# First layer's experts: row places and weights copied by GpSimd between its scatters, not by ScalarE

## The chip, the cores and the metric

One Trainium2 chip, of which one core runs the kernel. The metric is the device time of one execution in microseconds (us); every time below is one of these or is read from the trace of one profiled execution. Engines are named as the profile does: PE (TensorE) with its weight loads PEld, DVE (VectorE), ACT (ScalarE), POOL (GpSimd) and SP (SyncE, which only issues DMAs here). A queue's own view carries a q (SPq).

## What is computed

A block of two layers over 64 x 64 = 4096 tokens of width 256: cross-attention, a mixture of experts, cross-attention with a mask, a second mixture of experts, each added to its input. The change lies in the first mixture of experts, of which the reference says:

```python
router_logits = x @ gate_w.T
routing = softmax(router_logits)
topw, sel = top_k(routing, 2)                  # 16 experts, 2 per token
topw = topw / sum(topw)
combine = zeros((T, 16)).at[arange(T)[:, None], sel].set(topw)
hmid = silu(einsum('th,eih->tei', x, w1)) * einsum('th,eih->tei', x, w3)
hmid = hmid * combine[:, :, None]              # inner width 64
moe_out = einsum('tei,ehi->th', hmid, w2)
...
return moe_out + shared                        # shared: a gated expert that every token uses
```

## The kernel before

The kernel runs in stages, one after the other on the same engines: attention of the first layer, the shared expert with the routing, the first layer's experts, attention of the second layer with its routing, the second layer's experts, and the final sum. Both layers' experts are the same function `experts` (lines 779 to 1021); the first layer calls it with `bias` None, the second with a bias. All that follows is on the first.

The routing has written, for each expert, the rows of its tokens into a table in memory (`l_rows_in`). A row holds the token's 256 normalised numbers and, behind them, in column DEST the place where the result goes (in `l_by_token`, one place for each of a token's two experts) and in column WEIGHT the routing weight. `experts` takes the table in 80 blocks of 128 rows, two blocks (a pair) at a time: 40 pairs, numbered r, q or n. No loop is left at run time; each engine has a list of instructions written out in program order, and semaphores between engines set when each may run. There is no planner.

For each pair, in the order of the data:

- SP loads its two blocks of rows (`load`, L861) into `rows`, a ring of BODY = 6 pairs. From the seventh pair on it first waits for `tails_kept`, that is, for the copies at L925 and L927 of the pair whose place it takes.
- PE transposes the rows (L876) into PSUM, and ACT copies them out (L922, which raises `x_ready`).
- ACT then copies the two columns DEST and WEIGHT of the pair into `dest` and `weight` (L925, L927), rings of TAILS = 16 pairs; the second copy raises `tails_kept`. From the 17th pair on it first waits for the scatter of 16 pairs back (`rows_stored`), whose entry it overwrites. Then it copies the weights of the pair's two experts into `w_now` (L931).
- PE makes the gate and up products (L888). ACT applies SiLU to the one (L939), DVE multiplies it with the other (product, L968).
- PE makes the down product (L899). DVE multiplies it with `weight` into `outs` (`weigh`, L984), a ring of OUTS = 8 pairs. It first waits for the products, for `tails_kept` of the pair and for the scatter of eight pairs back. It raises `y_ready`.
- POOL scatters the two blocks of `outs` to the places in `dest` by indirect DMA (`store`, L1008). It first waits for `y_ready` of the pair and raises the counter `passed`; each scatter adds to `rows_stored`.

The engines work at different pairs at a time. In step r of its list PE makes the transposes of pair r + 2, the gate and up products of r + 1 and the down product of r - 1. ACT, in step r, copies the transposed rows, the two columns and the expert weights of pair r + 2, and applies SiLU for pair r + 1. DVE, in step n, weighs pair n - 2 and multiplies pair n. POOL has nothing in its list but the scatters. PSUM holds two pairs of each kind of product, so that PE waits for the engines that read them: with the transposes for L922, with the products for `a_ready` and with the down products for `y_ready`, each of two pairs back.

The next stage, attention of the second layer, loads from `l_by_token` what the scatters have written, and waits for all of them (`all_stored`).

Of the kernel before, what the change touches and what calls it, by code (L numbers as in the profile page):

```python
# [6 lines left out]
I32 = mybir.dt.int32  # L7
ALU = mybir.AluOpType
ACT = mybir.ActivationFunctionType
# [509 lines left out]
DEST, WEIGHT = H, H + 1  # L519
# [3 lines left out]
class Moe:  # L523
# [5 lines left out]
    def __init__(self, nc, name, experts, top, inner):  # L529
        self.name, self.E, self.K, self.I = name, experts, top, inner  # L530
        self.CAP = T + P
        self.NB = (T * top + experts * (P - 1)) // P + 1
        self.NB += -self.NB % 8
        self.spare = self.NB - T * top // P
        assert self.spare * P <= self.CAP
        rows = experts * self.CAP + self.spare * P
        self.rows_in = nc.dram_tensor(name + "_rows_in", (rows, RW), F32, kind="Internal").ap()

        self.by_token = nc.dram_tensor(name + "_by_token", (DUMP + P, H), F32, kind="Internal").ap()
# [239 lines left out]
def experts(stages, block, nc, sb, m, w_gu, w_down, bias, entered):  # L779
# [7 lines left out]
    BODY, RING, OUTS, TAILS = 6, 4, 8, 16  # L787
    ph = Stage(stages, f"{m.name}_experts")

    rows = ph.sbuf("rows", [P, BODY, 2, RW])  # L790
# [7 lines left out]
    dest = ph.sbuf("dest", [P, TAILS, 2])  # L798
    weight = ph.sbuf("weight", [P, TAILS, 2])
# [5 lines left out]
    rows_loaded = [ph.sem(f"rows_loaded{n}") for n in range(BODY)]  # L805
    rows_stored = [ph.sem(f"rows_stored{n}") for n in range(OUTS)]
    tails_kept = ph.sem("tails_kept")
    x_made, x_ready, w_ready = ph.sem("x_made"), ph.sem("x_ready"), ph.sem("w_ready")
# [6 lines left out]
    NP = NB // 2  # L815

    def done(eng, s, it, r):
        eng.wait_ge(s, it * BODY + (r + 1 + LD))

    def exists(it, r):  # L820
        return not isinstance(it, int) or 0 <= it * BODY + r < NP

    def run(eng, step):

        for r in range(-2, NP + 2):
            step(0, r)
# [7 lines left out]
    def block_experts(engine_type):  # L834
        loaded = {}

        def of_pair(it, r):

            first = r // 2 * 2
            if (str(it), first) not in loaded:  # L840
                _, loaded[str(it), first] = nc.values_load_multi_w_load_instructions(
                    m.block_expert[0:1, bass.ds(it * (2 * BODY) + 2 * first, 4)], (engine_type,), min_val=0,
                    max_val=m.E - 1, skip_runtime_bounds_check_because="block_tables bounds it by the last expert")
            return loaded[str(it), first][2 * (r - first):2 * (r - first) + 2]
        return of_pair

    @block.sync
    def _(sp):
        top = m.E * m.CAP + (m.spare - 1) * P
        entered.tables(sp)  # L850

        def load(r):
            _, at = nc.values_load_multi_w_load_instructions(
                m.block_row[0:1, 2 * r:2 * r + 2], (mybir.EngineType.SP,), min_val=0,
                max_val=top, skip_runtime_bounds_check_because="block_tables makes rows of whole blocks")
            if r == 0:
                sp.wait_ge(opened, 1)
            if r >= BODY:
                sp.wait_ge(tails_kept, r - BODY + 1)
            for b in range(2):  # L860
                sp.dma_start(rows[:, r % BODY, b, :], m.rows_in[bass.ds(at[b], P), :]).then_inc(rows_loaded[r % BODY], 16)  # L861

        for r in range(NP):
            load(r)
# [47 lines left out]
    @block.scalar  # L912
    def _(act):
        act.wait_ge(opened, 1)
        experts_of = block_experts(mybir.EngineType.Activation)

        def step(it, r):
            if exists(it, r + 2):
                q = r + 2
                done(act, x_made, it, q)  # L920
                done(act, gu_made, it, q - 2)
                nc.scalar.activation(rows_t[:, q % 2, :, :, :], ps_x[:, q % 2, :, :, :], ACT.Copy).then_inc(x_ready, 1)  # L922
                if q >= TAILS:
                    act.wait_ge(rows_stored[q % OUTS], 32 * ((q - TAILS) // OUTS + 1))
                nc.scalar.activation(dest[:, q % TAILS, :].bitcast(I32),  # L925
                                     rows[:, q % BODY, :, DEST].bitcast(I32), ACT.Copy)
                nc.scalar.activation(weight[:, q % TAILS, :], rows[:, q % BODY, :, WEIGHT], ACT.Copy).then_inc(tails_kept, 1)  # L927
            if exists(it, r + 2):
                e = experts_of(it, r + 2)
                for b in range(2):  # L930
                    last = nc.scalar.activation(w_now[:, r % 2, b, :, :].rearrange("p k n -> p (k n)"),  # L931
                                                w_gu[:, bass.ds(e[b], 1), :, :].rearrange("p a k n -> p (a k n)"), ACT.Copy)
                last.then_inc(w_ready, 1)
            if exists(it, r + 1):
                q = r + 1
                if bias is None:
                    done(act, gu_made, it, q)
                    done(act, a_ready, it, q - 2)
                    nc.scalar.activation(glu[I:P, q % 2, :, :], ps_gu[0:I, q % 2, 0, :, :], ACT.Silu).then_inc(function_ready, 1)  # L939
                else:  # L940
                    done(act, gate_ready, it, q)
                    done(act, a_ready, it, q - 2)
                    nc.scalar.activation(glu[:, q % 2, :, :], gate[:, q % 2, :, :], ACT.Sigmoid, scale=ALPHA)\
                        .then_inc(function_ready, 1)
        run(act, step)

    @block.vector
# [48 lines left out]
    @block.gpsimd  # L996
    def _(pool):
        for s in dict.fromkeys((x_made, x_ready, w_ready, gu_made, gate_ready, gu_used, function_ready, a_ready, y_made, y_ready)):
            pool.sem_inc(s, LD)
        entered(pool)  # L1000
        pool.sem_inc(opened, 1)

        def store(it, r):
            done(pool, y_ready, it, r)
            pool.sem_inc(passed, 1)
            for b in range(2):
                place = dest[:, r % TAILS, b:b + 1].bitcast(I32)
                pool.indirect_dma_start(m.by_token, bass.IndirectOffsetOnAxis(ap=place, axis=0),  # L1008
                                        outs[:, r % OUTS, b, :], None, bounds_check=T * m.K - 1, oob_is_err=False)\
                    .then_inc(rows_stored[r % OUTS], 16)  # L1010
        for r in range(NP):
            store(0, r)

    def all_stored(eng):
        for n in range(OUTS):
            eng.wait_ge(rows_stored[n], 32 * (NP // OUTS))
# [1210 lines left out]
def build_program(nc, ins, out):  # L2227


    with ExitStack() as ctx:  # L2230
# [41 lines left out]
        with nc.Block() as block:  # L2272
            temporary = Stage(stages, "setup")
            fold = Fold(temporary.part("fold"))
            setup1 = SetupAttention1(temporary.part("setup1"), nc, ins, sb, w1)
            zeroed = zero_operands(temporary, block, nc, sb, w_down0, m0.I)
            constants = Constants(temporary.part("constants"), nc, ins, sb, (m0, m1), zeroed)
            assert temporary.used[0] <= 5600
            setup_attention_weights(fold, block, nc, ins, sb)
            last_residual, finished = attention0(stages, block, kept.used, nc, ins, sb, w_down1, fold, setup1, constants, later,  # L2280
                                                 later_loaded)
            attention_semaphores = len(stages.semaphores)
            entered = shared_expert(stages, block, nc, sb, m0, w0, last_residual, finished, attention_semaphores, ((w_down1[:, :, :], ins["w_down1"]),), later_loaded, written)
            retired = len(stages.semaphores)
            first_stored, first_copied = experts(stages, block, nc, sb, m0, w_gu0, w_down0, None, entered)
            entered = attention1(stages, block, nc, ins, sb, m0, first_stored, first_copied, retired, m1, w1, w_gu1, pieces, later_loaded, written + 16)
            all_stored, _ = experts(stages, block, nc, sb, m1, w_gu1, w_down1, m1.block_bias, entered)
            combine1(stages, block, nc, sb, m1, out, weights, all_stored)
# [55 lines left out]
```

## Time and profile before

| what | value |
|---|---|
| time, median of 3 runs | 1707.98 us (1706.27 to 1710.0) |
| span of the profiled execution | 1756.3 us, 43979 instructions |
| PE busy in the span | 1543.9 us (88%) |
| PE weight loads | 1244.4 us (71%) |
| DVE | 1334.7 us (76%) |
| ACT | 1095.4 us (62%) |
| POOL | 1093.3 us (62%) |
| all L1008 scatters, both layers | 240, busy 244.1 us, idle before them 189.9 us |

The profile comes from one execution of the program, recorded by the hardware profiler. Its time is the span; the times of the runs come from executions without the profiler. Register moves, branches, semaphore instructions and the issuing of DMAs are not counted as busy, and the ends of matmuls are modelled. "Idle before" is the time an engine stood without work ahead of an instruction, and the name behind the arrow is what ended it; "issue" means that nothing the profile shows had to be waited for. The stage of the change lies between about 905 and 1056 us of the span.

### The profile page before, as it was taken

What the parts mean: (1) busy time and instruction counts of PE and PEld (TensorE: products, weight loads), DVE (VectorE), ACT (ScalarE), POOL (GpSimd) and SP (SyncE); (2) the same over time, 40 slices, a digit from 0 to 9 for tenths busy, and PEclk for the clock granted to TensorE, in tenths of its full rate; (3) what the DMA queues carried; (4) which work ended last, traced back from release to release, by engine and by line L of the source; (5) the groups of instructions that cost most, each with busy time, mean ns of one, the idle gap of its engine ahead of it and who ended that gap; (6) DMA issues with size and microseconds to landing.
All of it is one profiled execution on the core that took longest, in us unless ns stands there. A gap on an engine that the chain in (4) does not pass through costs nothing.

```text
span 1756.3 us, 43979 instructions
## 1 busy us (share of the span) xinstructions
PE 1543.9 (88%) x14968; PEld 1244.4 (71%) x14968; DVE 1334.7 (76%) x2901; ACT 1095.4 (62%) x3516; POOL 1093.3 (62%) x1111
## 2 busy tenths in 40 slices
PE   7999999999999999989968777998985179999966
PEld 6888888888888888866647663565654179998955
DVE  6889999989899989876624444788876258887876
ACT  5888888888888888843325544555551056666610
POOL 5676667676766676746735564657777736666642
PEclk9999999999999999989989987999995589999989
DMA  8400000000000000021245435112223955554456
GB/s 240 129 13 20 20 21 20 20 20 17 14 20 20 20 20 20 8 97 71 87 147 171 142 112 168 49 59 82 77 71 114 321 169 162 164 160 144 130 202 277
DMA packets 103082, 167.67 MB, mean 95 GB/s; under 512 B 20223, under 2 KB 75980, under 8 KB 102480
## 3 DMA queue, kind: packets, MB, share of 16 engines
q1 hardware_dynamic: 77136, 105.37, 19.6%
q0 software_dynamic: 22272, 56.15, 8.7%
q10 hardware_dynamic: 3456, 3.34, 0.6%
q8 instruction: 124, 2.03, 0.5%
q14 instruction: 94, 0.77, 0.1%
HBM read 95.31 MB, written 75.76 MB: 97 GB/s over the span
## 4 chain that ended last, share of the span: by engine, by line
PE 66%; issue 10%; DVE 8%; POOL 7%; DMA 2%; SPq 2%; another core or an unknown queue 2%; ACT 1%; ACTq 1%; DVEq 0%; POOLq 0%
PE layers_banks L321 14%; PE layers_banks L292 13%; PE layers_banks L307 9%; PE layers_banks L888 8%; PE layers_banks L899 5%; PE layers_banks L275 3%; PE layers_banks L281 3%; POOL l_rows_in L1180 3%; PE layers_banks L1270 3%; POOL l_by_token L1008 2%; PE layers_banks L876 2%; PE layers_banks L1283 1%; PE layers_banks L2159 1%; DMA l_rows_in<-layers_arena,l_routing_group_slots 1%
## 5 line engine op out<-in xcount | busy, mean ns | idle before, releaser
L466 POOL TENSOR_TENSOR w_down<-w_down,layers_arena 128x1024 f32<-128x1024 f32 x256 | 483.8, 1895 | 233.1 <-DVE layers_arena L420 232.1
L387 ACT ACTIVATE w_down<-layers_banks,layers_arena 128x256 f32<-128x256 f32 x1024 | 469.5, 499 | 2.4 <-DVE layers_arena L414 2.4
L1008 POOL DMA_INDIRECT l_by_token<-layers_arena x240 | 244.1, 1017 | 189.9 <-issue 112.8
L425 DVE COPY w_down<-layers_banks 128x1024 f32<-128x1024 f32 x256 | 312.3, 1220 | 40.9 <-PE layers_banks L307 36.6
L414 DVE TENSOR_REDUCE layers_arena<-layers_banks 128x4 f32<-128x1024 f32 x256 | 309.5, 1209 | 26.8 <-PE layers_banks L292 26.6
L292 PE MATMUL layers_banks<-layers_arena 64*128 64x256 f32 x2048 | 279.7, 385 | 1.8 <-ACT w_down L387 1.1
L321 PE MATMUL layers_banks<-w_down,layers_arena 128*64 128x256 f32 x2048 | 250.5, 386 | 1.6 <-DVE w_down L425 1.3
L387 ACT ACTIVATION_READ_ACCUMULATOR w_down<-layers_banks,layers_arena 128x1 f32 x1024 | 238.1, 233 | 0.0
L888 PE MATMUL layers_banks<-layers_arena 128*128 128x128 f32 x1600 | 206.4, 282 | 26.1 <-ACT layers_arena L931 20.5
L1180 POOL DMA_INDIRECT l_rows_in<-layers_arena,l_routing_group_slots x192 | 191.0, 995 | 57.6 <-issue 45.6
L307 PEld LDWEIGHTS layers_banks<-ident,w_down 64*128 64x128 f32 x4096 | 169.3, 138 | 77.2 <-issue 71.5
L888 PEld LDWEIGHTS layers_banks<-layers_arena 128*128 128x128 f32 x1600 | 194.0, 197 | 31.3 <-issue 31.2
L292 PEld LDWEIGHTS layers_banks<-layers_arena 64*128 64x128 f32 x2048 | 210.2, 189 | 4.2 <-issue 2.0
L307 PE MATMUL layers_banks<-ident,w_down 64*128 64x64 f32 x4096 | 179.6, 225 | 17.3 <-DVE w_down L425 3.4
L321 PEld LDWEIGHTS layers_banks<-w_down,layers_arena 128*64 128x64 f32 x2048 | 142.7, 137 | 62.0 <-DVE w_down L425 1.5
L984 DVE TENSOR_SCALAR layers_arena<-layers_banks,layers_arena 128x256 f32<-128x256 f32 x240 | 104.5, 477 | 69.6 <-PE layers_banks L899 35.6
L922 ACT ACTIVATE layers_arena<-layers_banks 128x512 f32<-128x512 f32 x120 | 70.5, 587 | 97.1 <-PE layers_banks L876 80.5
L351 ACT ACTIVATE layers_arena<-layers_banks 128x512 f32<-128x512 f32 x128 | 75.8, 593 | 83.3 <-PE layers_banks L281 83.3
L931 ACT ACTIVATE layers_arena<-weights 128x512 f32 (+1 forms) x240 | 119.7, 547 | 3.8 <-issue 3.8
L876 PE MATMUL layers_banks<-ident,layers_arena 128*128 128x128 f32 x480 | 75.9, 283 | 43.8 <-DMA layers_arena<-l_rows_in 43.8
L955 DVE TENSOR_SCALAR layers_arena<-layers_banks,l_block_bias 128x128 f32<-128x128 f32 x160 | 48.7, 346 | 86.1 <-PE layers_banks L888 82.2
L876 PEld LDWEIGHTS layers_banks<-ident,layers_arena 128*128 128x128 f32 x480 | 63.0, 148 | 57.6 <-issue 44.6
(227 smaller groups left out, 2567.2 us busy)
## 6 DMA issues: line engine op xcount, KB each, us to landing
layers_arena<-l_rows_in SPq DMA_DIRECT2D x240, 136.0 KB
weights<-l_by_token SPq DMA_DIRECT2D x32, 512.0 KB, 9.5
layers_arena<-in_ctx SPq DMA_DIRECT2D x64, 128.0 KB, 2.8
layers_arena<-l_by_token SPq DMA_DIRECT2D x32, 256.0 KB, 2.7
weights<-in_w_gu SPq DMA_DIRECT2D x16, 512.0 KB
l_rows_in<-zeros SPq DMA_DIRECT2D x1, 4352.0 KB
x_sb<-in_x SPq DMA_DIRECT2D x32, 128.0 KB, 2.5
w_down<-in_w_down SPq DMA_DIRECT2D x1, 4096.0 KB
```

Source lines behind the costliest of these rows:

```text
L292: last = nc.tensor.matmul(ps_s[:, b, 2 * h + qt, :], q_sb[half, p % 2, b, qt * P:(qt + 1) * P], ctx_d[half, p // TILE % 2, b, :], start=Tr ...
L307: last = nc.tensor.transpose(ps_t[:, d, kt, c * S:(c + 1) * S], prob[half, n % 4, c, kt * P:(kt + 1) * P], ident[half, half])
L321: last = nc.tensor.matmul(ps_qo[b * S:(b + 1) * S, 0, 0:A_N], vb[:, p // TILE % 2, kt, b, head * S:(head + 1) * S], prob_t[:, p % 2, b, kt ...
L387: last = nc.scalar.activation(prob[:, n % 4, c, :], ps_s[:, n % 2, c, :], ACT.Exp, bias=negmax[:, n % 2, c:c + 1], accum_out=sums[:, n % 2 ...
L414: nc.vector.tensor_reduce(negmax[:, n % 2, :], ps_s[:, n % 2, :, :], AX.X, ALU.max, negate=True).then_inc(max_ready, 1)
L425: nc.vector.tensor_copy(prob_t[:, n // 2 % 2, n % 2, :, :, :].rearrange("p k c (d s) -> p d (k c) s", d=2), ps_t[:, :, :, :].rearrange("p ...
L466: nc.gpsimd.tensor_tensor(prob[:, n % 4, :, :], prob[:, n % 4, :, :], rsum[:, n % 2, :].unsqueeze(2).to_broadcast([P, 4, A_N]), ALU.mult). ...
L876: last = nc.tensor.transpose(ps_x[:, q % 2, b, kt, :], rows[:, q % BODY, b, kt * P:(kt + 1) * P], sb["ident"][:, :])
L888: last = nc.tensor.matmul(ps_gu[:, q % 2, u, b, :], w_now[:, q % 2, b, kt, u * P:(u + 1) * P], rows_t[:, q % 2, b, kt, :], start=(kt == 0) ...
L931: last = nc.scalar.activation(w_now[:, r % 2, b, :, :].rearrange("p k n -> p (k n)"), w_gu[:, bass.ds(e[b], 1), :, :].rearrange("p a k n - ...
L1008: pool.indirect_dma_start(m.by_token, bass.IndirectOffsetOnAxis(ap=place, axis=0), outs[:, r % OUTS, b, :], None, bounds_check=T * m.K - 1 ...
L1180: pool.indirect_dma_start(m.rows_in, bass.IndirectOffsetOnAxis(ap=self.slots[:, slot, n:n + 1], axis=0), xn[:, j, :], None).then_inc(self. ...
```

## The change

For the first layer alone (`bias is None`), ACT no longer copies the columns DEST and WEIGHT, nor does it wait for the scatter of 16 pairs back. POOL makes the two copies, in a new function `keep_tails(q)`, with the same rings, the same wait and the same semaphore, and waits for the rows of the pair to be loaded. It makes those of the first four pairs ahead of its first scatter, and from then on those of pair r + 4 behind the two scatters of pair r. Ahead of each `store(0, r)`, while r + 4 < 40, it waits until `tails_kept` has reached r + 4, that is, until its own copies so far have ended. SP's load now waits for `x_ready` of the pair whose place it takes, besides `tails_kept`.

```diff
--- before.py
+++ after.py
@@ -857,6 +857,8 @@
                 sp.wait_ge(opened, 1)
             if r >= BODY:
                 sp.wait_ge(tails_kept, r - BODY + 1)
+                if bias is None:
+                    done(sp, x_ready, 0, r - BODY)
             for b in range(2):
                 sp.dma_start(rows[:, r % BODY, b, :], m.rows_in[bass.ds(at[b], P), :]).then_inc(rows_loaded[r % BODY], 16)
 
@@ -920,11 +922,13 @@
                 done(act, x_made, it, q)
                 done(act, gu_made, it, q - 2)
                 nc.scalar.activation(rows_t[:, q % 2, :, :, :], ps_x[:, q % 2, :, :, :], ACT.Copy).then_inc(x_ready, 1)
-                if q >= TAILS:
-                    act.wait_ge(rows_stored[q % OUTS], 32 * ((q - TAILS) // OUTS + 1))
-                nc.scalar.activation(dest[:, q % TAILS, :].bitcast(I32),
-                                     rows[:, q % BODY, :, DEST].bitcast(I32), ACT.Copy)
-                nc.scalar.activation(weight[:, q % TAILS, :], rows[:, q % BODY, :, WEIGHT], ACT.Copy).then_inc(tails_kept, 1)
+                if bias is not None:
+                    if q >= TAILS:
+                        act.wait_ge(rows_stored[q % OUTS], 32 * ((q - TAILS) // OUTS + 1))
+                    nc.scalar.activation(dest[:, q % TAILS, :].bitcast(I32),
+                                         rows[:, q % BODY, :, DEST].bitcast(I32), ACT.Copy)
+                    nc.scalar.activation(weight[:, q % TAILS, :], rows[:, q % BODY, :, WEIGHT], ACT.Copy)\
+                        .then_inc(tails_kept, 1)
             if exists(it, r + 2):
                 e = experts_of(it, r + 2)
                 for b in range(2):
@@ -1008,8 +1012,24 @@
                 pool.indirect_dma_start(m.by_token, bass.IndirectOffsetOnAxis(ap=place, axis=0),
                                         outs[:, r % OUTS, b, :], None, bounds_check=T * m.K - 1, oob_is_err=False)\
                     .then_inc(rows_stored[r % OUTS], 16)
+
+        def keep_tails(q):
+            pool.wait_ge(rows_loaded[q % BODY], 32 * (q // BODY + 1))
+            if q >= TAILS:
+                pool.wait_ge(rows_stored[q % OUTS], 32 * ((q - TAILS) // OUTS + 1))
+            nc.gpsimd.tensor_copy(dest[:, q % TAILS, :].bitcast(I32), rows[:, q % BODY, :, DEST].bitcast(I32))
+            nc.gpsimd.tensor_copy(weight[:, q % TAILS, :], rows[:, q % BODY, :, WEIGHT]).then_inc(tails_kept, 1)
+
+        AHEAD = 4
+        if bias is None:
+            for q in range(AHEAD):
+                keep_tails(q)
         for r in range(NP):
+            if bias is None and r + AHEAD < NP:
+                pool.wait_ge(tails_kept, r + AHEAD)
             store(0, r)
+            if bias is None and r + AHEAD < NP:
+                keep_tails(r + AHEAD)
 
     def all_stored(eng):
         for n in range(OUTS):
```

## Rows read from the trace of the kernel before

**Rows 1.** The page's head: span and instructions.

```profile
span 1756.3 us, 43979 instructions
```

**Rows 2.** Windows: stretch, length, busy us (count) of PE PEld DVE ACT POOL, PEclk, DMA, GB/s.

```profile
20.00:780.00 760.00, 737.14 (x9198) 614.07 (x9195) 680.40 (x914) 646.48 (x2454) 517.50 (x382) 1.00 0.11 33
924.00:1056.00 132.00, 102.25 (x592) 85.86 (x590) 57.80 (x156) 65.69 (x216) 78.91 (x80) 0.91 0.44 138
```

**Rows 3.** The chain that ended last, 1035 to 1065: start us, us, what.

```profile
1049.13 2.10 DMA l_by_token<-layers_arena
...
1057.78 4.41 DMA layers_arena<-l_by_token
```

**Rows 4.** Groups by line and form, 905 to 1060: busy, mean ns, idle before.

```profile
L1008 POOL DMA_INDIRECT l_by_token<-layers_arena x80 | 78.9, 986 | 73.9 <-DVE layers_arena L984 47.8 <-issue 26.2
...
L876 PE MATMUL layers_banks<-ident,layers_arena 128*128 128x128 f32 x160 | 26.9, 295 | 7.8 <-DMA layers_arena<-l_rows_in 7.8
...
L922 ACT ACTIVATE layers_arena<-layers_banks 128x512 f32<-128x512 f32 x40 | 23.9, 597 | 42.5 <-PE layers_banks L876 31.2 <-DMA x_sb<-in_x 7.1 <-issue 3.7
...
L939 ACT ACTIVATE layers_arena<-layers_banks 64x256 f32<-64x256 f32 x40 | 15.1, 376 | 25.6 <-remote 15.2 <-PE layers_banks L888 9.1 <-issue 0.6
...
L925 ACT ACTIVATE layers_arena<-layers_arena 128x2 int32<-128x2 int32 x40 | 7.8, 196 | 0.0
...
L927 ACT ACTIVATE layers_arena<-layers_arena 128x2 f32<-128x2 f32 x40 | 7.8, 194 | 0.0
```

**Rows 5.** Timeline of POOL, 905 to 1070: start us, us, what, idle before and releaser.

```profile
924.29 1.01 POOL L1008 DMA_INDIRECT l_by_token<-layers_arena  x1 [21.86 <-DVE layers_arena L984]
...
930.29 0.98 POOL L1008 DMA_INDIRECT l_by_token<-layers_arena  x1 [1.11 <-issue]
...
937.52 0.98 POOL L1008 DMA_INDIRECT l_by_token<-layers_arena  x1 [2.38 <-issue]
...
968.67 0.98 POOL L1008 DMA_INDIRECT l_by_token<-layers_arena  x1 [2.88 <-DVE layers_arena L984]
...
969.96 0.99 POOL L1008 DMA_INDIRECT l_by_token<-layers_arena  x1 [0.31 <-issue]
...
979.05 0.98 POOL L1008 DMA_INDIRECT l_by_token<-layers_arena  x1 [2.94 <-DVE layers_arena L984]
...
1054.29 0.99 POOL L1008 DMA_INDIRECT l_by_token<-layers_arena  x1 [0.30 <-issue]
```

**Rows 6.** Timeline of all engines, 966 to 980.

```profile
971.04 1.06 PE L888 MATMUL layers_banks<-layers_arena 128*128 128x128 f32 x8
...
971.95 1.13 PE L899 MATMUL layers_banks<-weights,layers_arena 128*128 x4
...
977.26 0.38 ACT L939 ACTIVATE layers_arena<-layers_banks 64x256 f32<-64x256 f32 x1 [2.95 <-remote]
...
977.32 0.88 DVE L984 TENSOR_SCALAR layers_arena<-layers_banks,layers_arena 128x256 f32<-128x256 f32 x2 [5.01 <-PE layers_banks L899]
```

**Rows 7.** Timeline of all engines, 890 to 960: transposes of PE.

```profile
918.91 0.60 PE L876 MATMUL layers_banks<-ident,layers_arena 128*128 128x128 f32 x4
...
922.32 0.60 PE L876 MATMUL layers_banks<-ident,layers_arena 128*128 128x128 f32 x4
...
927.19 0.60 PE L876 MATMUL layers_banks<-ident,layers_arena 128*128 128x128 f32 x4
```

**Rows 8.** Timeline of POOL, 1195.9 to 1202: the next layer's routing.

```profile
1196.07 0.19 POOL L1175 COPY layers_arena<-l_place 128x4 int32<-128x4 int32 x1
...
1196.20 0.19 POOL L1176 COPY layers_arena<-l_weight 128x4 f32<-128x4 f32 x1
...
1196.67 1.06 POOL L1180 DMA_INDIRECT l_rows_in<-layers_arena,l_routing_group_slots  x1 [0.29 <-POOL layers_arena L1176]
...
1200.58 0.96 POOL L1180 DMA_INDIRECT l_rows_in<-layers_arena,l_routing_group_slots  x1 [0.30 <-issue]
...
1201.57 1.05 POOL L1457 TENSOR_TENSOR layers_arena<-layers_arena,minus_half 128x4 f32<-128x4 f32 x1
```

## The prediction

> **What bounds the kernel now.** The profiled execution spans 1756.3 us [rows 1]; the timed median is 1707.98 (1706.27 to 1710.0), 48.3 us less. The change touches one stage, the first layer's experts, 40 pairs of blocks, from the first scatter at 924.29 to the end of the last at 1055.28 [rows 5]. I read the stage first in the chain of waits. Its last part runs through POOL's scatters, then the landing of the last of them, then the loads of the scattered rows by the next stage [rows 3]. So whatever moves the last scatter moves the end.
>
> Then the groups of the stage. POOL's 80 scatters are busy 78.9 us and idle 73.9 before: 21.9 of that is the start, 26.2 is some 0.30 between one and the next, and the remaining 25.9 are waits for DVE's L984 (47.8 less the 21.9), eleven by count in POOL's timeline [rows 4]. So POOL takes 1.29 from one scatter to the next while it has work [rows 5], 2.58 a pair; 40 pairs at that pace take 80 x 0.99 + 79 x 0.30 = 102.5. The stage takes 131.0. The timeline shows how the difference comes: runs of six scatters (three pairs), then 2.4 to 3.0 us of nothing; runs begin at 968.67 and 979.05, 10.4 apart [rows 5], 3.45 a pair.
>
> What ends these waits is odd, and the forecast hangs on it. DVE's L984 at 977.32 waits for the down products, whose matmuls began at 971.95 and by the record ended at 973.08; ACT's L939 at 977.26 waits for the gate products of 971.04, ended at 972.10 [rows 6]. Both start over 4 us late and within 0.06 us of each other, just after POOL's run stopped. PE's results are told late while POOL scatters, and come all at once when it stops. Where they are not held, PE turns a pair in 2.44: transposes began at 922.32 and, two pairs on, at 927.19 [rows 7], before the first run of scatters had lasted long. That is faster than POOL's 2.58.
>
> Are these holds in the timed runs? The profiled execution has 48.3 us that those do not have. From 20 to 780 us PE is busy 737 of 760 at clock 1.00 [rows 2], so little of it can lie there. The 25.9 us of this stage are the largest single block of waits whose cause had already ended. I take the holds as belonging mostly to the profiled execution (some 7 to 3). Without them POOL's own pace bounds the stage.
>
> **The change part by part.** *ACT loses* 80 copies of 196 and 194 ns [rows 4], overlapped, about 0.2 us a pair. ACT is busy 65.7 of 132 us there [rows 2] and waits 42.5 us before L922 and 25.6 before L939, for PE [rows 4]. The saving goes into those waits: 0. Were ACT the bound, it would be 40 x 0.2 = 8 us; ACT's wait for an old scatter (16 pairs back) goes too and is worth nothing, as the scatter of eight pairs back is awaited by DVE anyway.
>
> *SP gains* a wait on the transposed copy, and its wait for the row copies of six pairs back now rests on POOL, which makes them after the scatters of ten pairs back. So a pair's way, from its load through every engine to its own scatter, must fit into ten pairs of POOL's pace, 25.8 us at today's 2.58. The first pair's whole way, with the wait for the stage to open, took no more than the 21.86 that POOL waited for it [rows 5]. 0 us, then. If that cover went, late rows would stand as waits of PE; today these come to 7.8 us in all [rows 4], and I take that as the bound. DVE may lead POOL by four pairs, not eight, as the weights of pair n are copied after scatter n-4; behind a POOL that is the bound this costs nothing either.
>
> *The first four pairs* are copied before the first scatter. The fourth pair's transposes, which need its rows, ran at 918.91 [rows 7]; the first scatter started at 924.29 [rows 5]. 0 us.
>
> *POOL gains* two small copies and two waits in each of the 36 gaps after pairs 0 to 35. The copies of the routing's scatter have almost the same form (128x4 against 128x2): 0.19 each, the second 0.13 behind the first [rows 8]. A POOL operation starts 0.03 after a scatter ends (1201.54 to 1201.57 [rows 8]). So the copies end 0.03 + 0.13 + 0.19 = 0.35 after the pair's second scatter.
>
> What follows is the main term. The next pair now first waits for these very copies (tails_kept at r + 4), ahead of its wait for y_ready. Queued behind that wait on POOL's queue: the wait for y_ready, the count of passed, the move of the offsets and both scatters; behind the scatters wait all of the next stage and, through outs, DVE. How long a scatter takes to start once a wait ends is bounded by two rows. Where the wait stands on the scatter itself, with nothing between, it is 0.28 (copy ended 1196.39, scatter 1196.67 [rows 8]). Where the queue had to pass its wait first, and only then issue, it is 0.85 (L984 ended 977.32 + 0.88 = 978.20, scatter at 979.05 [rows 5, 6]). Today the 0.85 shows only in the eleven waits; with a pair ready, the queue runs ahead while POOL scatters, and 0.30 is left. After the change the wait on the copies cannot be passed ahead, since they run after the scatters. The situation is that of the second row, on the very instruction that is moved behind the wait, so I take 0.85. The gap between pairs is then 0.35 + 0.85 = 1.20 instead of 0.30; at the lower bound 0.35 + 0.28 = 0.63.
>
> The sum of POOL's work: 40 pairs of 2.27 (0.98 + 0.30 + 0.99) = 90.8; 35 gaps of 1.20 = 42.0; one of 0.64 after pair 35, whose follower has no wait; three of 0.30. Together 134.3, or 3.47 a pair, more than PE's 2.44, so POOL bounds it throughout. Without holds the stage today is 102.5 plus the early waits, in which supply was late: 0.8 at 930.29 and 2.1 at 937.52 beyond the usual 0.30 [rows 5], 105.4 in all. Difference **+28.9 us**. Against the profiled execution's own 131.0 the same 134.3 is only +3.3: a profile after should span about 1760 if gaps of 1.20 let PE's results through once a pair, while the timed runs lose 29.
>
> The clock adds nothing: 0.91 is granted over the stage [rows 2], and with POOL as the bound a slower matmul is hidden.
>
> A rule to set against this: ACT, PE and POOL are busy 50, 77 and 60% of the stage [rows 2], so by busy time POOL has 40% to spare, and 36 x 0.32 = 11.5 us of copies would vanish in it, with PE still the bound. The Trainium skill, Perfetto Trace Analysis, section Identifying the Most-Contended Engine, says to take the engine of highest occupancy as the bound, and that occupancy is a fair measure for GPSIMD. By that rule the change gives 0 and 1708. The trace speaks against it here: of every 1.29 us between scatters only 0.99 is told as busy [rows 5].
>
> **The rivals.** (1) *The holds are in the timed runs too.* Then the stage takes 131.0 today and 134.3 after: 1707.98 + 3.3 = 1711.3; with a little of the gap hidden, no change, which is also what busy time would say. For it: nothing in the trace marks the holds as the profile's. Against: the 48.3 us.
> (2) *The queue is quick after its own copies* (gap 0.63), without holds: 90.8 + 36 x 0.63 + 0.9 = 114.4 against 105.4, +9: 1717. For it: [rows 8]. Against: there the wait stands on the scatter, here ahead of four other steps.
> (3) *Faster.* The holds are in the timed runs, the gap is short, and the pause after every pair lets PE's results through, so that the 2.4 to 3.0 us waits go: 114.4 against 131.0, -16.6: 1691. For it: results came through about 1 us after each run stopped. It decides where the gap is under 1.1 us: (131.0 - 90.8 - 1.5) / 35.
>
> **How the numbers follow.** Forecast (gap 1.20, no holds) 0.55: 1707.98 + 28.9 = 1736.9, own range 1728 to 1742. Rival 1, 0.20, at 1711; rival 2, 0.13, at 1717; rival 3, 0.12, at 1691. The range runs from 1707 to 1742 and leaves out rival 3 and what lies above the forecast. A measurement of this kernel can tell about 0.2% (3.4 us) from no change. Faster by more is rival 3, 0.12; within it most of rival 1, 0.16; slower is the rest, 0.72.
>
> **What would show it.** In the profile after: scatters in pairs, not in sixes; 1.1 to 1.25 us from the end of a pair's second scatter to the next pair's first, with two copies of some 0.19 in its first third; 3.4 to 3.5 from pair to pair; DVE's L984 no longer bunched in threes. Gaps of 0.6 would show rivals 2 or 3. A profile span some 3 us longer beside a time some 29 longer would show that the holds are the profile's; both some 3 longer, rival 1. PE waiting for loaded rows in the middle of the stage, or DVE for the weights, would make the forecast wrong in a way that I have costed at 0.

## The result, and the profile after

The changed kernel takes 1743.5 us (median of 4 runs, 1740.49 to 1745.08) against 1708.99 for the kernel before on the same chip (1706.27 to 1713.61). The medians, of four runs each, stand 34.5 us apart. The ratio on record for these runs is lower than that of the medians (1.0202): 1.0189, with a 95% interval of 1.0175 to 1.0204, which of 1708.99 is 32.3 us (29.9 to 34.9). The forecast was 1736.9, +28.9 on a median of 1707.98 (ratio 1.0169), and its range ended at 1742 (1.0199), which the median passes narrowly and the ratio on record does not reach. The way, the stage and the mechanism were as forecast; the loss was larger by 3.4 us by the ratio, by 5.6 by the medians.

The page's head, and the windows of the stage in the columns of [rows 2]:

```profile
span 1741.9 us, 44037 instructions
...
924.00:1056.00 132.00, 97.02 (x592) 79.22 (x591) 58.06 (x156) 59.61 (x146) 87.04 (x149) 0.97 0.45 139
```

The span is now 1.9 us below the time of the same execution (1743.77), which is one of the four timed ones; the section on the profile before has the times from executions without the profiler, which does not hold here. The span of [rows 1] stood 48.3 above the times; that is taken up with the first experiment.

The timeline of POOL from 905 to 1075, to be read beside [rows 5]: start, duration, what, and the idle time before it with its releaser.

```profile
924.53 1.00 POOL L1012 DMA_INDIRECT l_by_token<-layers_arena  x1 [7.46 <-DVE layers_arena L988]
925.84 0.99 POOL L1012 DMA_INDIRECT l_by_token<-layers_arena  x1 [0.30 <-issue]
926.80 0.23 POOL L1020 COPY layers_arena<-layers_arena 128x2 int32<-128x2 int32 x1
926.92 0.22 POOL L1021 COPY layers_arena<-layers_arena 128x2 f32<-128x2 f32 x1
928.02 0.98 POOL L1012 DMA_INDIRECT l_by_token<-layers_arena  x1 [0.88 <-POOL layers_arena L1021]
...
1049.56 0.98 POOL L1012 DMA_INDIRECT l_by_token<-layers_arena  x1 [0.16 <-issue]
...
1058.58 0.98 POOL L1012 DMA_INDIRECT l_by_token<-layers_arena  x1 [0.30 <-issue]
```

Scatters come in pairs. From the end of a pair's second scatter (925.84 + 0.99 = 926.83) to the next pair's first (928.02) it is 1.19: the copies end at 927.14, 0.31 after the scatter, and then POOL stands for 0.88. 33 of the 35 gaps are 1.19 to 1.21, two are 1.5. Behind pair 35, whose follower has no wait, the same two copies leave a gap of 0.48 (the scatter at 1049.56 starts 0.16 after them). From the first scatter to the end of the last the stage takes 1059.56 - 924.53 = 135.0 us; the forecast was 134.3.

The chain of waits through one pause (start, length, what; POOLq is the queue) takes the 0.88 apart:

```profile
950.12 0.98 POOL l_by_token L1012
951.11 0.20 POOL layers_arena L1020
951.31 0.12 POOL layers_arena L1021
951.43 0.02 issue
951.46 0.04 POOLq L1009
951.50 0.07 issue
951.56 0.03 POOLq L1012
951.59 0.49 issue
952.08 0.03 POOLq L1012
952.11 0.20 issue
952.30 0.98 POOL l_by_token L1012
```

The queue passes its wait at 951.46, counts `passed` and moves the bound of the first scatter into a register from 951.56 to 951.59. The bound of the second is moved 0.49 after that, at 952.08; I read the 0.49 as the handing over of the first scatter, which stands between the two moves. The first scatter starts 0.20 after the second move.

The groups by line and form, 905 to 1070, beside [rows 4]: busy, mean ns, idle before and what ended it.

```profile
L1012 POOL DMA_INDIRECT l_by_token<-layers_arena x80 | 78.7, 984 | 52.5 <-POOL layers_arena L1021 27.4 <-issue 13.5 <-DVE layers_arena L988 11.6
...
L878 PE MATMUL layers_banks<-ident,layers_arena 128*128 128x128 f32 x160 | 25.6, 285 | 9.5 <-DMA layers_arena<-l_rows_in 9.5
L924 ACT ACTIVATE layers_arena<-layers_banks 128x512 f32<-128x512 f32 x40 | 23.9, 596 | 48.0 <-PE layers_banks L878 47.8
...
L1020 POOL COPY layers_arena<-layers_arena 128x2 int32<-128x2 int32 x40 | 8.6, 216 | 12.1 <-DMA layers_arena<-l_rows_in 12.1
L1021 POOL COPY layers_arena<-layers_arena 128x2 f32<-128x2 f32 x40 | 8.5, 212 | 0.0
```

ACT's L925 and L927 are gone, and ACT still waits 48.0 us for the transposes at L878. PE waited 9.5 us for rows, against 7.8 in [rows 4].

### The profile page after: what moved, and what is told of

Same layout as the page of the kernel before. It is cut to its first block, busy times and chain, and to the rows that moved or that the text cites. A ratio compares the mean times of both kernels' runs of the same rounds, so it can differ in the third digit from the quotient of the medians.

```text
span 1741.9 us, 44037 instructions
## 1 busy us (share of the span) xinstructions
PE 1526.2 (88%) x14968; PEld 1232.9 (71%) x14968; DVE 1332.5 (76%) x2901; ACT 1094.8 (63%) x3436; POOL 1099.9 (63%) x1191
## 4 chain that ended last, share of the span: by engine, by line
PE 67%; POOL 11%; issue 9%; DVE 7%; DMA 3%; SPq 1%; ACT 0%; ACTq 0%; POOLq 0%; DVEq 0%
PE layers_banks L321 14%; PE layers_banks L292 13%; PE layers_banks L307 9%; PE layers_banks L890 9%; POOL l_rows_in L1200 4%; PE layers_banks L901 4%; PE layers_banks L1290 3%; PE layers_banks L275 3%; PE layers_banks L281 3%; POOL l_by_token L1012 3%; PE layers_banks L878 2%; DMA l_rows_in<-layers_arena,l_routing_group_slots 2%; PE layers_banks L1303 1%; PE layers_banks L2179 1%; DVE weights L1893 1%
## 5 line engine op out<-in xcount | busy, mean ns | idle before, releaser
L1012 POOL DMA_INDIRECT l_by_token<-layers_arena x240 | 239.8, 999 | 159.2 <-issue 91.5
L988 DVE TENSOR_SCALAR layers_arena<-layers_banks,layers_arena 128x256 f32<-128x256 f32 x240 | 104.5, 477 | 71.2 <-issue 50.0
L878 PE MATMUL layers_banks<-ident,layers_arena 128*128 128x128 f32 x480 | 75.1, 281 | 45.8 <-DMA layers_arena<-l_rows_in 45.8
L878 PEld LDWEIGHTS layers_banks<-ident,layers_arena 128*128 128x128 f32 x480 | 61.4, 145 | 59.2 <-issue 44.7
```

The source lines that it names most:

```text
L878: last = nc.tensor.transpose(ps_x[:, q % 2, b, kt, :], rows[:, q % BODY, b, kt * P:(kt + 1) * P], sb["ident"][:, :])
```

## The experiments

The kernel before, run beside each on the same chip, had medians between 1708.99 and 1710.37; the ratio is to its own. "Stage" is the time from the first scatter's start to the last one's end in the run's profile, "gap" that from one pair's scatters to the next pair's in steady state.

| run | time, us | ratio to before (95%) | gap | stage |
|---|---|---|---|---|
| before, again | 1709.36 | 0.9997 (0.9987 to 1.0007) | 0.30 | 102.9 |
| changed kernel | 1743.5 | 1.0189 (1.0175 to 1.0204) | 1.19 | 135.0 |
| spare copies, no wait | 1716.83 | 1.0040 (1.0027 to 1.0053) | 0.47 | 109.0 |
| spare copies and wait | 1742.09 | 1.0185 (1.0172 to 1.0199) | 1.19 | 134.7 |
| changed, wait for older copies | 1716.13 | 1.0040 (1.0024 to 1.0056) | 0.47 | 109.0 |
| changed, wait at second scatter | 1715.86 | 1.0041 (1.0027 to 1.0054) | 0.47 | 109.3 |
| changed, bound in register | 1739.94 | 1.0175 (1.0161 to 1.0189) | 1.1 | 132.5 |
| changed, wait last | 1737.3 | 1.0158 (1.0144 to 1.0172) | 1.1 | 131.5 |
| changed, both of these | 1720.24 | 1.0068 (1.0054 to 1.0082) | 0.59 | 113.0 |
| before, bound in register | 1709.01 | 0.9994 (0.9985 to 1.0003) | 0.30 | 103.0 |
| before, one scatter a pair | 1726.71 | 1.0104 (1.0083 to 1.0124) | - | 97.4 |
| changed, one scatter a pair | 1725.9 | 1.0094 (1.0079 to 1.0108) | - | 97.2 |

**The kernel before, again** (no edit):

> The kernel before, unchanged, for a second profile. Theory (the waits of POOL and the held results of PE belonged to the one profiled execution, not to the times): the stage's scatters follow each other at 1.29 us with few waits, about 105 us from the first scatter to the end of the last, and the span is about 1707 us. Rival 1 (they are in every execution): the stage takes about 131 us again, and the time of 1708 comes from somewhere else.

The page's head of this run, then its timeline of POOL, then its scatters' group by line and form, 905 to 1062:

```profile
span 1706.7 us, 43979 instructions
```

```profile
921.01 1.00 POOL L1008 DMA_INDIRECT l_by_token<-layers_arena  x1 [20.82 <-DVE layers_arena L984]
922.32 0.99 POOL L1008 DMA_INDIRECT l_by_token<-layers_arena  x1 [0.30 <-issue]
...
1022.92 0.98 POOL L1008 DMA_INDIRECT l_by_token<-layers_arena  x1 [0.30 <-issue]
```

```profile
L1008 POOL DMA_INDIRECT l_by_token<-layers_arena x80 | 78.8, 985 | 44.9 <-DVE layers_arena L984 26.0 <-issue 18.9
```

All 79 gaps are 0.30 or 0.31 and the stage takes 1023.90 - 921.01 = 102.9. The waits for L984 and the late results of PE [rows 5, 6] are not there, nor the early waits at 930.29 and 937.52. (Of the eleven waits that the prediction counts, POOL's timeline shows nine of 2.4 to 3.0; the other two are gaps of the usual 0.30 that are put down to L984.) They belonged to the one execution that was profiled first, not to the kernel and not to profiling as such, since this profile's span is 1.8 below its own time (1708.46). The two spans differ by 49.6: 28.1 in this stage (131.0 against 102.9), 3.3 before it and 18.2 behind it. What disturbed that execution stays open; none of the later profiles shows it.

**Is POOL's pause all of it?** The kernel before keeps ACT's copies, and POOL makes two spare ones of the same size behind each of the first 36 pairs (the line that sets up `spare` is left out here):

```diff
...
         for r in range(NP):
             store(0, r)
+            if bias is None and r < 36:
+                nc.gpsimd.tensor_copy(spare[:, r, 0:2].bitcast(I32), sb["ident"][:, 0:2].bitcast(I32))
+                last = nc.gpsimd.tensor_copy(spare[:, r, 2:4], sb["ident"][:, 2:4])
```

> The kernel before with two copies of the same size (128x2, from a constant into a spare tile that nobody reads) on POOL behind each of the first 36 pairs' scatters, and no wait for them. ACT keeps its own copies. Theory: gap 0.48 instead of 0.30, 36 x 0.18 = 6.5 us, about 1715. Rival (what counts is that ACT, SP or DVE now hang on POOL): no change, 1709.

The second kernel also waits for them:

```diff
...
         for r in range(NP):
+            if bias is None and 0 < r <= 35:
+                pool.wait_ge(spare_kept, r)
             store(0, r)
...
+                last.then_inc(spare_kept, 1)
```

> The same spare copies on POOL, and ahead of each pair's scatters a wait for the newest of them. ACT keeps its own copies, SP and DVE wait for ACT as before, so that only POOL's pause of the changed kernel is left. Theory (the pause is all of it): 1743, as the changed kernel. Rival (a part comes from SP's or DVE's new dependence on POOL): less than that by that part, between 1715 and 1735.

Its timeline of POOL:

```profile
949.18 0.99 POOL L1010 DMA_INDIRECT l_by_token<-layers_arena  x1 [0.30 <-issue]
950.15 0.22 POOL L1018 COPY layers_arena<-ident 128x2 int32<-128x2 int32 x1
950.27 0.21 POOL L1019 COPY layers_arena<-ident 128x2 f32<-128x2 f32 x1
951.36 0.98 POOL L1010 DMA_INDIRECT l_by_token<-layers_arena  x1 [0.88 <-POOL layers_arena L1019]
```

The kernel before took 1710.37 beside these two, so the copies alone cost 6.5 us, with the wait 31.7. The latter is the changed kernel again (1.0185 against 1.0189), though here ACT copies as before and neither SP nor DVE hangs on POOL. So what ACT was spared, SP's added wait and DVE's shorter lead come to nothing that can be measured, together (the intervals of the two ratios are some 0.0014, or 2.4 us, to either side).

**Which wait?** In the changed kernel the wait asks only for the pair's own copies, made four pairs earlier:

```diff
             if bias is None and r + AHEAD < NP:
-                pool.wait_ge(tails_kept, r + AHEAD)
+                pool.wait_ge(tails_kept, r + 1)
             store(0, r)
```

> The changed kernel, whose wait ahead of a pair's scatters asks only for the copies of that pair, which were made four pairs earlier, and no longer for the newest ones. Everything else stays on POOL. Theory (the pause is the wait on the newest copies, 0.88 of 1.19 us): the gap falls to about 0.5, as after pair 35 of the changed kernel, where no such wait stands (0.48); 35 x 0.7 = 25 us less than the changed kernel, about 1719, 10 us above the kernel before. Rival (the copies themselves or their shared memory port cost it): the gap stays near 1.2 and the time at 1743.

The timeline of POOL of this run:

```profile
950.58 0.98 POOL L1012 DMA_INDIRECT l_by_token<-layers_arena  x1 [0.30 <-issue]
951.53 0.23 POOL L1020 COPY layers_arena<-layers_arena 128x2 int32<-128x2 int32 x1
951.65 0.23 POOL L1021 COPY layers_arena<-layers_arena 128x2 f32<-128x2 f32 x1
952.04 0.98 POOL L1012 DMA_INDIRECT l_by_token<-layers_arena  x1 [0.16 <-issue]
```

The copies still stand between the scatters, but the next scatter starts 0.16 after them. That one number in the wait is worth 135.0 - 109.0 = 26 us of the stage, and 27 by the medians.

**Does a wait on the newest copies cost wherever it stands?** It is moved to the pair's second scatter:

```diff
             for b in range(2):
+                if bias is None and b == 1 and r + 4 < NP:
+                    pool.wait_ge(tails_kept, r + 4)
                 place = dest[:, r % TAILS, b:b + 1].bitcast(I32)
...
         for r in range(NP):
-            if bias is None and r + AHEAD < NP:
-                pool.wait_ge(tails_kept, r + AHEAD)
             store(0, r)
```

> The changed kernel, with its wait for the newest copies moved from ahead of a pair's first scatter to ahead of its second. POOL still waits, in every pair, for the very copies it has just made. Theory (not the wait costs, but that the first scatter can only be handed to the engine behind it; at the second scatter the wait ends while the first one runs): gap between pairs 0.47, inside a pair 0.30, stage about 109 us, 1716 as with the early wait. Rival (a wait on one's own newest result costs by itself, wherever it stands): 1743.

The timeline of POOL of this run:

```profile
951.48 0.98 POOL L1014 DMA_INDIRECT l_by_token<-layers_arena  x1 [0.30 <-issue]
952.44 0.22 POOL L1022 COPY layers_arena<-layers_arena 128x2 int32<-128x2 int32 x1
952.56 0.21 POOL L1023 COPY layers_arena<-layers_arena 128x2 f32<-128x2 f32 x1
952.93 0.98 POOL L1014 DMA_INDIRECT l_by_token<-layers_arena  x1 [0.16 <-POOL layers_arena L1023]
```

No. POOL waits for the very same copies in each pair, and the scatters run as with the early wait: gap 0.47, and 0.30 inside a pair (951.48). In the trace the queue moves the bound of a pair's first scatter at 950.75, long before the copies at 952.44, and that of the second, behind the wait, at 952.81, as they end. So the first scatter has been handed over when the copies end, and the second is handed over while the first runs.

**What lies bare behind the wait?** Two edits of the changed kernel, alone and together. First the scatter's bound in a register, so that nothing is moved for a scatter:

```diff
+        limit = pool.to_reg(T * m.K - 1)
...
-                                        outs[:, r % OUTS, b, :], None, bounds_check=T * m.K - 1, oob_is_err=False)\
+                                        outs[:, r % OUTS, b, :], None, bounds_check=limit, oob_is_err=False)\
```

> The changed kernel with the scatter's bound held in a register; the wait for the newest copies stays where it was, ahead of the wait for y_ready and the count of passed, as an instruction of its own on POOL's queue. Theory (0.49 us go by while the scatter is handed from the queue to the engine; this is hidden where the wait stands on the scatter itself, and lies bare behind any wait that the queue must pass first): gap about 1.1, some 3 us less than the changed kernel, 1740. Rival (the move of the bound was what cost): gap 0.6, 1721.

Its chain of waits through one pause:

```profile
952.53 0.13 POOL layers_arena L1023
952.66 0.03 issue
952.68 0.04 POOLq L1011
952.73 0.74 issue
953.47 0.98 POOL l_by_token L1014
```

Then the wait directly ahead of the first scatter, the bound moved as before:

```diff
             pool.sem_inc(passed, 1)
+            if bias is None and r + 4 < NP:
+                pool.wait_ge(tails_kept, r + 4)
             for b in range(2):
...
-            if bias is None and r + AHEAD < NP:
-                pool.wait_ge(tails_kept, r + AHEAD)
             store(0, r)
```

> The changed kernel with the wait directly ahead of the first scatter's call, but the bound still moved into its register for each scatter, so that this move stands between the wait and the scatter. Theory: the queue must pass the wait before the move, gap 1.1, about 1740. Rival (the place of the wait behind y_ready and passed was enough): gap 0.6, 1721.

And both edits in one kernel:

> The changed kernel, with the wait for the newest copies put directly ahead of the pair's first scatter, behind the wait for y_ready and the count of passed, and with the scatter's bound held in a register, so that no move stands between the wait and the scatter. Theory, by the routing's scatter of the kernel before, where the wait stands on the scatter itself (0.28 from the copy's end): gap 0.35 + 0.28 = 0.63, 35 x 0.56 = 20 us less than the changed kernel, 1723. Rival (handing over the scatter itself takes the 0.5 us that stand between the two moves): gap 1.1, about 1740.

The timeline of POOL with both:

```profile
952.09 0.98 POOL L1016 DMA_INDIRECT l_by_token<-layers_arena  x1 [0.30 <-issue]
953.05 0.22 POOL L1024 COPY layers_arena<-layers_arena 128x2 int32<-128x2 int32 x1
953.17 0.21 POOL L1025 COPY layers_arena<-layers_arena 128x2 f32<-128x2 f32 x1
953.66 0.98 POOL L1016 DMA_INDIRECT l_by_token<-layers_arena  x1 [0.28 <-POOL layers_arena L1025]
```

With the register alone POOL still stands 953.47 - 952.66 = 0.81 after the copies: the move was cheap, what follows a wait on the queue was not. With the place alone the move stands between, and the gap stays at 1.1. Only where nothing is between the wait and the scatter does the scatter start 0.28 after the copy (last timeline, POOL) and the gap fall to 0.59. The register alone takes 2.5 us off the stage, the place alone 3.5, the two together 22.0 (3.6, 6.2 and 23.3 by the medians).

The control, the kernel before with the bound in a register (the diff of the first edit):

> The kernel before with the bound held in a register. Control: the moves run ahead of the engine there, gaps stay at 0.30, no change, 1709.

Nothing: there the moves run ahead.

**Does the pause cost only because POOL is the bound?** Both kernels scatter only the first block of each pair, so half of the results is missing; zeros are written in their place ahead of the stage (last edit), and `SENT` is what a pair now adds to `rows_stored`. The same change in two more waits is left out here:

```diff
...
+    SENT = 16 if bias is None else 32
...
-                dve.wait_ge(rows_stored[n % OUTS], 32 * (n // OUTS))
+                dve.wait_ge(rows_stored[n % OUTS], SENT * (n // OUTS))
...
-            for b in range(2):
+            for b in range(1 if bias is None else 2):
                 place = dest[:, r % TAILS, b:b + 1].bitcast(I32)
...
+        later += [(m0.by_token[0:T * m0.K, :].rearrange("(c p) h -> p c h", p=P),
+                   sb["zeros"][:, 0:H].unsqueeze(1).to_broadcast([P, T * m0.K // P, H]))]
```

> The kernel before with only the first of each pair's two scatters in the first layer (the other half of the result is left at zeros, which are written ahead of the stage). POOL then needs 1.29 us a pair. Theory: PE with its 2.44 a pair becomes the bound, stage about 40 x 2.44 = 98 us against 102.9, about 1705. Control for the next run.

> The changed kernel with only the first of each pair's two scatters (the other half is left at zeros). POOL's pair is 0.98 + 1.20 = 2.18 us, below PE's 2.44. Theory (the pause costs only because POOL is the bound): no difference to the same cut of the kernel before, within 3 us; if ACT's 0.2 us a pair are worth something once POOL is not the bound, up to 8 us faster. Rival (the dependence of DVE or SP on POOL, or a lag of PE's results, costs by itself): slower by 10 to 30 us.

First, fifth, 37th and last scatter in the timeline of POOL, the kernel before and then the changed one, each cut to half:

```profile
946.43 1.00 POOL L1009 DMA_INDIRECT l_by_token<-layers_arena  x1 [20.29 <-DVE layers_arena L985]
...
956.85 0.98 POOL L1009 DMA_INDIRECT l_by_token<-layers_arena  x1 [2.42 <-DVE layers_arena L985]
...
1038.17 0.98 POOL L1009 DMA_INDIRECT l_by_token<-layers_arena  x1 [1.74 <-DVE layers_arena L985]
...
1042.89 0.98 POOL L1009 DMA_INDIRECT l_by_token<-layers_arena  x1 [0.45 <-issue]
```

```profile
945.47 1.00 POOL L1013 DMA_INDIRECT l_by_token<-layers_arena  x1 [7.46 <-DVE layers_arena L989]
...
955.65 0.98 POOL L1013 DMA_INDIRECT l_by_token<-layers_arena  x1 [1.86 <-DVE layers_arena L989]
...
1036.94 0.98 POOL L1013 DMA_INDIRECT l_by_token<-layers_arena  x1 [1.69 <-DVE layers_arena L989]
...
1041.66 0.98 POOL L1013 DMA_INDIRECT l_by_token<-layers_arena  x1 [0.45 <-issue]
```

The stages take 97.4 and 97.2 us. POOL now waits for DVE's L985 and L989. From the fifth scatter to the 37th a pair takes 2.54 in both, (1038.17 - 956.85) / 32 and (1036.94 - 955.65) / 32; only the last three follow faster. So the pace at which pairs come to POOL is 2.54, little below POOL's own 2.58, and not the 2.44 that was read from two pairs of PE [rows 7]. The times differ by 0.8. The pause is there and costs nothing, and ACT's lighter load gains nothing either. The expected 1705 was missed: the stage was as expected, but it starts 25 us late (946 against 921), and the zeros are the one edit ahead of it. Both kernels have them, so the comparison stands.

## Why the prediction held, and where it was off

- **What bounds the stage.** POOL's own pace of 2.58 a pair, as forecast from 0.99 + 0.30. The undisturbed kernel runs at it without a wait: 102.9, which is what the prediction's 80 x 0.99 + 79 x 0.30 comes to (it has 102.5). It is the bound by little, though. With POOL relieved a pair takes 2.54, so the 2.44 read for PE was too fast; against the 3.47 after the change either leaves POOL the bound.
- **The holds.** The forecast took them for the profiled execution's, 7 to 3, and the times bear it out: rival 1 (1711), which needed them in the timed runs, falls with the second profile of before. But the text made them a property of profiling ("a profile after should span about 1760"); the profile after spans 1741.9. That step missed. They were one execution's, and the bunching of DVE's L984, named as a sign of the change, is absent from the second profile of before too.
- **The gap.** Forecast 0.35 + 0.85 = 1.20, measured 0.31 + 0.88 = 1.19. That the sum is so close is luck in part: one term was 0.04 too long, the other 0.03 too short. The row taken for it was the right one of the two (a wait the queue must pass first), and the reason given, that what stands behind the wait on the queue lies bare, is what the last experiments show. Of the steps named there it is the handing over that counts; the move, which is of the bound and not of the offsets, is small (0.88 with it, 0.81 without). The lower bound (rival 2 and rival 3) is real too, 0.59, but only where the wait stands on the scatter.
- **The size.** The term that was mis-sized is the stage of today, "105.4 in all". It counted two early waits (0.8 and 2.1) as supply that was late in every execution; they belonged to the disturbed one. With 102.9 in its place, and 135.0 for 134.3, the sum is +32.1, against 32.3 by the ratio on record; the 34.5 of the medians lies inside its interval. The spans of the two profiles differ by 35.2: 32.1 in the stage, 3.5 before it and -0.5 after it. The 3.5 are there before anything that was changed has run: the routing's first scatter, far ahead of the stage, starts at 793.67 in the second profile of before and at 797.19 in the changed kernel. Over the profiles of whole scatters it starts at 793.7 to 797.2, later in most of the slower kernels. Why is not shown, nor whether the times hold such a part.
- **The zeros.** ACT's saving, SP's wait and the first four pairs were costed at 0, and the run with the pause alone leaves no room for them beyond its interval. DVE does now stand at its limit of four pairs: in the profile after, L988 starts at 986.19, 0.10 after the copies that it waits for ended (985.88 + 0.21). POOL reaches that pair only four pairs later, so it costs nothing, as was said.
- **Busy time as a guide.** In the undisturbed stage (921 to 1024) PE is busy 91.6 of 103 us with matmuls and 78.2 with weight loads, POOL 78.8. Taken by matmuls, as the prediction took it, PE would be the bound and 1708 the time after. The measurement decides otherwise: POOL at 77% had nothing to spare, as each scatter brings 0.30 that is not told as busy. The rule quoted from the Trainium skill, Perfetto Trace Analysis, section Identifying the Most-Contended Engine, sets matmul busy time aside for TensorE and judges it by the arithmetic done and by the busy share of weight loads. By weight loads PE (76%) and POOL (77%) stand level here, which settles nothing.

What the queue does agrees with the Trainium skill, Perfetto Trace Analysis, sections DMA Instruction — SWDGE (GPSIMD) and Sequencer-only Instruction (DRAIN, etc). There GpSimd's DMA is pushed into a wait queue, where it waits for its semaphores while the sequencer goes on, whereas an instruction of the sequencer itself waits in the sequencer. Here the first kind of wait left 0.28 from the copy to the scatter, the second 0.81 to 0.88.

## What to carry to other kernels

When work is put between two operations of a busy engine, look less at its length than at the wait that comes with it: the copies cost 0.17 a gap, the wait on them 0.72. Wait for the oldest result that will do, or at a later instruction, and a wait that must be on the newest belongs directly on the instruction that needs it. And before trusting pauses in a profile whose span lies well above the times, take a second profile.

## What the runs showed of the hardware

- From the end of one scatter to the start of the next it takes 0.30 with nothing between; two copies of 0.2 each, overlapping and partly in that time, make it 0.47. The copies' own busy time (17.1 us in all) overstates what they cost the stage without the wait (6.1).
- Handing a scatter from POOL's queue to the engine takes about 0.5 (0.49 between the queue's two moves), hidden while POOL is busy (gap 0.30) and bare after a wait in the queue (0.81 to 0.88 from copy to scatter, against 0.28 with the wait directly on the scatter).
- One execution of the kernel before had PE's results taken up 4 to 5 us after their recorded end while POOL scattered (977.32 against 973.08, 977.26 against 972.10 [rows 6]), and its span was 49.6 us longer than in the second profile; in none of the twelve later profiles, of this kernel and its variants, does the span stand above the time.
